# Perceiver layer on eight cores: feed-forward, zero-point, context and scaling work placed in other steps and heads

## What was changed

No operation is added or dropped and none changes its shape. The tables of steps and heads get new entries, `ff_sizes` for chunks 4 and 5 are both issued in step 0, and those for chunks 10 and 11 in step 26 and head 2. With three or more units in a step, `ff_sizes` comes ahead of the step's third unit rather than behind the last. Three heads fewer have their first bank rescaled by ScalarE, so VectorE does 14 of them where it did 11. The pieces' loads are released by other units.

```diff
--- before.py
+++ after.py
@@ -294,29 +294,29 @@
 
 
         PAIR_STEPS = UNITS // PAIRS
-        TURN_V_STEP, SCORES_STEP, TURN_KEY_STEP = 8, (10, 11), 7
-        SOFTMAX_1_STEP, EXP_STEP, SOFTMAX_2_STEP = 12, 14, 15
-        CONTEXT_STEP, HIGH_STEP, LOW_STEP = (18, 21), (18, 21), (19, 22)
-        SCORES_HEAD = {4: 3}
-        CONTEXT_HEAD = {1: (1, 1), 3: (2, 0), 7: (2, 1), 12: (3, 0), 17: (3, 1)}
-        SOFTMAX_1_HEAD, EXP_HEAD, SOFTMAX_2_HEAD = {5: 3}, {7: 3}, {8: 3}
-        POINT_STEP = {3: 2, 4: 3, 6: 4, 8: 5, 10: 6, 12: 7, 14: 8, 16: 9, 18: 10, 20: 11, 22: 12, 23: 13, 25: 14}
-
-        LOAD_UNIT = {**{2 * i - 5: i for i in range(4, 13)}, 20: 13, 21: 14, 22: 15, 23: 16}
-        POINT_HEAD = {2: 15, 7: 16, 14: 17, 18: 18, 23: 19}
-
-
-
-
-        FF_SIZE_STEP = {1: 4, 2: 5, 6: 6, 7: 7, 13: 8, 15: 9, 21: 10, 23: 11}
-
-        FF_PART_STEP = {2: (2, (0,)), 3: (2, (1, 2)), 4: (2, (3,)), 5: (2, (4, 5)), 6: (2, (6,)),
-                        8: (3, (0,)), 9: (3, (1, 2)), 10: (3, (3,)), 11: (3, (4, 5)), 13: (3, (6,)),
-                        16: (4, (0,)), 17: (4, (1,)), 19: (4, (2,)), 22: (4, (3,)), 25: (4, (4,))}
-        FF_PART_HEAD = {2: (4, (5,)), 4: (4, (6,)), 6: (5, (0,)), 9: (5, (1,)), 11: (5, (2,)), 13: (5, (3,)), 15: (5, (4,)), 17: (5, (5,)), 20: (5, (6,))}
-
-
-        SCALAR_HEADS = (0, 1, 2, 3, 4, 5, 6, 7, 8, 9, 11, 12, 13, 15, 17, 18, 20, 22, 24)
+        TURN_V_STEP, SCORES_STEP, TURN_KEY_STEP = 6, (10, 11), 5
+        SOFTMAX_1_STEP, EXP_STEP, SOFTMAX_2_STEP = 11, 14, 16
+        CONTEXT_STEP, HIGH_STEP, LOW_STEP = (19, 21), (19, 22), (20, 23)
+        SCORES_HEAD = {2: 3}
+        CONTEXT_HEAD = {4: (1, 1), 10: (2, 0), 14: (2, 1), 16: (3, 0), 20: (3, 1)}
+        SOFTMAX_1_HEAD, EXP_HEAD, SOFTMAX_2_HEAD = {3: 3}, {7: 3}, {13: 3}
+        POINT_STEP = {0: (2,), 1: (3,), 4: (4,), 6: (5, 6), 9: (7,), 15: (8, 9), 19: (10,), 20: (11,), 21: (12,), 23: (13,), 24: (14,)}
+
+        LOAD_UNIT = {2: (4, 5, 6), 3: (7,), 6: (8,), 8: (9,), 13: (10,), 14: (11,), 17: (12,), 18: (13, 14), 22: (15, 16)}
+        POINT_HEAD = {0: (15,), 6: (16,), 8: (17,), 20: (18,), 26: (19,)}
+
+
+
+
+        FF_SIZE_STEP = {0: (4, 5), 3: (6,), 5: (7,), 10: (8,), 11: (9,), 26: (10,)}
+        FF_SIZE_HEAD = {2: (11,)}
+
+        FF_PART_STEP = {0: ((2, 0), (2, 1), (2, 2), (2, 3)), 2: ((2, 4),), 4: ((2, 5),), 5: ((2, 6),), 7: ((3, 0), (3, 1), (3, 2)), 10: ((3, 3),
+                        (3, 4), (3, 5)), 12: ((3, 6),), 13: ((4, 0),), 15: ((4, 1),), 16: ((4, 2),), 17: ((4, 3), (4, 4)), 20: ((4, 5),)}
+        FF_PART_HEAD = {0: ((4, 6),), 7: ((5, 0),), 8: ((5, 1),), 15: ((5, 2),), 16: ((5, 3), (5, 4)), 23: ((5, 5), (5, 6))}
+
+
+        SCALAR_HEADS = (0, 1, 2, 4, 7, 8, 10, 13, 15, 16, 17, 18, 20, 23, 24, 26)
 
         def by_blocks(ap):
             return ap.rearrange("p (b e) -> p b e", e=MX)
@@ -909,12 +909,10 @@
                         softmax_1(pair)
                     if since == SOFTMAX_2_STEP:
                         softmax_2(pair)
-                if s in POINT_STEP:
-                    zero_point(POINT_STEP[s])
-                if s in FF_PART_STEP:
-                    c, parts = FF_PART_STEP[s]
-                    for k in parts:
-                        ff_part(c, k)
+                for i in POINT_STEP.get(s, ()):
+                    zero_point(i)
+                for c, k in FF_PART_STEP.get(s, ()):
+                    ff_part(c, k)
             rope_products(UNITS - 1)
             softmax_2(2)
 
@@ -929,12 +927,10 @@
                     softmax_1(SOFTMAX_1_HEAD[h])
                 if h in SOFTMAX_2_HEAD:
                     softmax_2(SOFTMAX_2_HEAD[h])
-                if h in POINT_HEAD:
-                    zero_point(POINT_HEAD[h])
-                if h in FF_PART_HEAD:
-                    c, parts = FF_PART_HEAD[h]
-                    for k in parts:
-                        ff_part(c, k)
+                for i in POINT_HEAD.get(h, ()):
+                    zero_point(i)
+                for c, k in FF_PART_HEAD.get(h, ()):
+                    ff_part(c, k)
                 if h not in SCALAR_HEADS:
                     scale_output(h)
             for n in range(KC):
@@ -1101,13 +1097,17 @@
 
             act.wait_ge(ratios_ready, 1)
             for s in range(STEPS):
-                for u in units(s):
+                for n, u in enumerate(units(s)):
+                    if n == 2:
+                        for c in FF_SIZE_STEP.get(s, ()):
+                            ff_sizes(c)
                     if s - u < KC - 1:
                         scale_bank(u, s - u)
                     else:
                         unit_out(u)
-                if s in FF_SIZE_STEP:
-                    ff_sizes(FF_SIZE_STEP[s])
+                if len(units(s)) <= 2:
+                    for c in FF_SIZE_STEP.get(s, ()):
+                        ff_sizes(c)
                 for pair in range(PAIRS):
                     since = s - PAIR_STEPS * pair
                     if since == TURN_V_STEP:
@@ -1121,6 +1121,8 @@
                     context_high(*CONTEXT_HEAD[h])
                 if h in EXP_HEAD:
                     exp_s(EXP_HEAD[h])
+                for c in FF_SIZE_HEAD.get(h, ()):
+                    ff_sizes(c)
                 for k in range(2):
                     if k == 1 or h in SCALAR_HEADS:
                         act.wait_ge(o_done[k], h + 1)
@@ -1204,9 +1206,10 @@
 
                 po.wait_ge(h_done[u % BANKS], KC * (u // BANKS) + g + 1)
                 load_piece(i)
-            for u, i in LOAD_UNIT.items():
-                assert i < SLOTS or u >= 2 * (i - SLOTS) + KC + 1
-                load_after(i, u, 0)
+            for u, pieces_of in LOAD_UNIT.items():
+                for i in pieces_of:
+                    assert i < SLOTS or u >= 2 * (i - SLOTS) + KC + 1
+                    load_after(i, u, 0)
             load_after(17, UNITS - 1, 0)
             load_after(18, UNITS - 1, 1)
             load_after(19, UNITS - 1, KC - 1)
```

## The program it belongs to

```python
x = x + xattn(layernorm(x), ctx_4096, Wq, bq, Wk, bk)   # 32 tokens per sequence on 257 keys
# 4-bit weights, 32 query heads, 8 key-value heads, head size 128, scale groups of 128 rows
h = layernorm(x)
q = h @ ((qw_q - 8) * repeat(scales_q, 128, axis=0))    # k and v in the same way
q, k = rope(q), rope(k)
ctx = softmax(causal(q @ k.T / sqrt(128))) @ v          # 4 query heads to one key-value head
x = x + ctx @ ((qw_o - 8) * repeat(scales_o, 128, axis=0))
h = layernorm(x)                                        # feed-forward 512 -> 1376 -> 512
gate, up = mx6(h) @ mx4(w_gate).T, mx6(h) @ mx4(w_up).T # blocks of 32 share an exponent
x = x + mx6(silu(gate) * up) @ mx4(w_down).T
```

## Where the time went without the edit

| what | value |
|---|---|
| median of 3 runs | 236.47 us (236.42 to 237.83) |
| the profiled execution | 237.7 us; its slowest core's span 235.9 us |
| spans of the 8 cores | 229.4 to 235.9 us |
| busy: PE, DVE, ACT | 176.5 us (75%), 188.2 us (80%), 156.8 us (66%) |
| ACT L1069, 144 rescalings in the projection | 58.8 us |
| ACT L1129, 98 rescalings in the output heads | 37.3 us |
| ACT L1022, 12 `ff_sizes` | 17.6 us |
| DVE L718, 12 roundings, one `ff_part` each | 19.1 us |
| DVE L755, 20 zero points | 13.7 us |
| DVE L859, 16 rotary products (others write other tiles) | 19.4 us |
| median landing of a weight piece | 6.8 us |

### Profiler output for the unedited kernel

One profiled execution on the slowest core, in us unless ns is written; L12 is line 12 of the kernel. 1 busy time (PEld: TensorE's weight loads), 2 busy tenths in 40 slices (PEclk: granted clock), 3 DMA queues, 4 the chain that ended last, 5 costly groups with the idle time before them and its releaser, 6 DMA issues.

```text
span 235.9 us, 4285 instructions; the slowest of 8 cores (229.4 to 235.9 us)
## 1 busy us (share of the span) xinstructions
PE 176.5 (75%) x1667; PEld 112.1 (48%) x1667; DVE 188.2 (80%) x279; ACT 156.8 (66%) x375; POOL 26.0 (11%) x41
## 2 busy tenths in 40 slices
PE   0329898599767856976797877649968789999852
PEld 0218684113335534744474555537836557544320
DVE  0899882736619999999999997896699895798991
ACT  2331621201399999999999999874899799653420
POOL 0200000030011000000000102000000000022860
PEclk9999999855997999999999999995999999999999
DMA  6989999959989989479526895980799406000002
GB/s 148 255 273 299 326 320 313 308 183 142 271 126 172 253 129 285 77 120 300 94 44 106 115 149 90 149 157 3 129 204 185 101 9 116 0 0 3 0 0 90
DMA packets 27587, 35.64 MB, mean 151 GB/s; under 512 B 18472, under 2 KB 18856, under 8 KB 27568
## 3 DMA queue, kind: packets, MB, share of 16 engines
q1 hardware_dynamic: 24688, 24.89, 38.3%
q0 software_dynamic: 2880, 10.49, 27.9%
HBM read 41.01 MB, written 0.52 MB: 176 GB/s over the span
## 4 chain that ended last, share of the span: by engine, by line
DVE 42%; PE 19%; SPq 16%; ACT 9%; DMA 6%; issue 5%; POOL 1%; POOLq 1%; DVEq 0%; ACTq 0%
SPq L359 7%; DVE region L859 6%; DMA region<-ctx 6%; PE ps L576 6%; PE ps L472 5%; DVE FI L718 4%; ACT ps L1069 4%; DVE WR L755 4%; SPq L361 3%; DVE region L897 3%; DVE FM L711 3%; SPq L349 2%; DVE XN L859 2%; DVE FM L727 2%; PE ps L527 2%
## 5 line engine op out<-in xcount | busy, mean ns | idle before, releaser
L499 PE MATMUL ps<-lnT,WR 128*128 128x256 f16 x384 | 54.9, 280 | 22.6 <-ACT ps L1069 18.0
L1069 ACT ACTIVATE ps<-ps,RQ 128x256 f32<-128x256 f32 x144 | 58.8, 581 | 3.4 <-PE ps L499 3.2
L499 PEld LDWEIGHTS ps<-lnT,WR 128*128 128x128 f16 x384 | 33.2, 100 | 43.0 <-ACT ps L1069 35.9
L1129 ACT ACTIVATE ps<-ps,RO 128x256 f32<-128x256 f32 x98 | 37.3, 573 | 4.8 <-PE ps L576 4.6
L576 PE MATMUL ps<-region,WR 128*128 128x256 f16 x256 | 33.5, 277 | 5.1 <-ACT ps L1129 2.9
L576 PEld LDWEIGHTS ps<-region,WR 128*128 128x128 f16 x256 | 23.1, 99 | 14.4 <-issue 8.1
L1188 POOL DMA_DIRECT2D WR<-pieces x20 | 11.3, 563 | 125.8 <-PE ps L499 75.7
L1084 ACT ACTIVATE region<-ps,SQ 128x256 f32<-128x256 f32 x48 | 23.4, 616 | 0.7 <-PE ps L499 0.7
L859 DVE TENSOR_TENSOR region<-region,CT 128x1024 f32<-128x1024 f32 x16 | 19.4, 1219 | 1.1 <-ACT region L1084 1.1
L718 DVE TENSOR_TENSOR FI<-FA,FI 128x1408 f16<-128x1408 f32 x12 | 19.1, 1617 | 0.0
L1022 ACT ACTIVATE FT<-FA 128x1408 bf16<-128x1408 bf16 x12 | 17.6, 1465 | 0.7 <-DMA FA<-ff 0.7
(11 more groups left out here) (118 smaller groups left out, 262.1 us busy)
## 6 DMA issues: line engine op xcount, KB each, us to landing
WR<-pieces POOLq DMA_DIRECT2D x20, 512.0 KB, 6.8
FA<-ff SPq DMA_DIRECT2D x12, 704.0 KB, 8.8
region<-ctx_t SPq DMA_DIRECT2D x8, 514.0 KB, 18.3
region<-ctx SPq DMA_DIRECT2D x8, 512.0 KB, 16.5
WR<-wq_t SPq DMA_DIRECT2D x1, 1024.0 KB, 12.8
WR<-wk SPq DMA_DIRECT2D x1, 1024.0 KB, 14.9
X<-x SPq DMA_DIRECT2D x1, 512.0 KB, 5.1
out<-region SPq DMA_DIRECT2D x2, 256.0 KB, 2.5
```

Source lines behind the costliest of these rows:

```text
L499: mm = pe.matmul(ps[:, PROJECT_BANK[b], m * TOK:(m + 1) * TOK], w, lnT[:, z, g], start=(g == 0 and m == 0 and z == 0), stop=(z == 1), skip ...
L1069: ins = act.activation(at, at, ACT.Identity, scale=RQ[:, g, 2 * u + m:2 * u + m + 1])
L1129: ins = act.activation(at, at, ACT.Identity, scale=RO[:, h, n:n + 1])
```

## A guess before measuring

It took ScalarE and VectorE as full in the projection and the heads as a chain of TensorE and rescalings. Projection 1.5 us longer, heads 4 us shorter: -2.5 us, so 234.0 us, range 230.5 to 238.0.

## Measured

The kernel now needs 1.7% more time.

The changed kernel takes 240.99 us (median of 4, 239.46 to 241.88) where the kernel before takes 237.07 us beside it. The ratio is 1.0169, 95% interval 1.0118 to 1.0221: slower by 1.7%, about 4 us. The rows of before were of core 5, so the place of each event is compared, not only its time of day.

What follows compares the result with a forecast made beforehand.

Steps and rivals of the forecast that it cites:

- ScalarE and VectorE are both full in the projection: Projection: ScalarE busy for 10.00 and VectorE for 9.97 us of 10 before the change.
- The projection sheds 3 us of size operations from ScalarE, but early parts and the wait for chunk 5 make it end 1.5 us later after all: Projection: 3 us off ScalarE, against step 0 held to about 66.3 us and VectorE's added early parts; end 1.5 us later.
- VectorE's early parts make rotary products late: Projection: one more VectorE part (1.6 us) and many early parts make rotary products run late and hold the moves out.
- The wait for the context subtraction before head 3 goes, and the last scores run at full clock: Output heads: TensorE's 3.23 us wait should go; with half of ScalarE's idle filled and the clock holding, about 5 us together.
- The heads get 4 us shorter, as ScalarE's idle time there fills and the clock holds: Output heads: about 5 us from waits, idle and clock, 2 us from fewer rescalings, 3 us back for two size operations.
- Three fewer rescalings of a bank give 2 us: Output heads: three fewer bank rescalings on ScalarE, 0.76 us each, give about 2 us.
- The way to the other side, a stall at steps 16 to 20 and 239 us: Projection: late zero points 8 and 9 stall TensorE, some 6 us lost against 4 gained; slower by over 1%: chance 0.18.

## Looking back

### Why the prediction was wrong

I forecast 234.0 us, a gain of 2.5 us; the change lost 1.7% (240.99 us against 237.07).

**The main cause.** The change puts ScalarE's size operation on feed-forward chunk 6 into step 3 of the projection, where it stood in step 6. The chunk has not landed then: in the changed kernel's slowest core ScalarE idles 7.32 us for it, and TensorE, which waits for ScalarE's rescalings, 8.20 us (3.9 to 8.2 us on the eight cores). In the kernel before, this one number changed to 3 gave 245.07 us (ratio 1.038). In the changed kernel with VectorE's old tables, putting the sizes of chunks 6 and 7 back brought the ratio from 1.0247 to 0.9968, 2.8% or about 6.6 us.

**A second cause hides behind it.** With the sizes alone put back the kernel still took 238.49 us (1.0098). VectorE does parts of a feed-forward pair, 6.4 us long, ahead of the rotary products that the first scores need, and TensorE waited 3.5 to 5.4 us there. VectorE's feed-forward parts and zero points were put back together, so that the parts alone do it is read from the trace. The two overlap in the changed kernel, so undoing either alone gives little or nothing (1.0098 with the sizes back, 1.0247 with VectorE's tables back); undoing both gives the time of before, 236.48 us (0.9968, 0.9920 to 1.0015). That settles where the 1.7% came from.

Point by point:

- *ScalarE and VectorE are both full in the projection.* Right, but it did not follow that time lost there stays lost. The first scores start 8.5 us later than before, measured from the first projection matmul (31.7 us before, 40.2 after, medians of the cores), and the projection ends 2.6 us later.
- *The projection sheds 3 us of size operations from ScalarE, but early parts and the wait for chunk 5 make it end 1.5 us later after all.* This step failed: the wait for chunk 6 is missing from the sum. I checked the arrival of data for the sizes in step 0 (chunk 5, against 66.3 us) and not for the one in step 3. Its load is issued when piece 2 has landed, which I had put at 71.4 us myself, and a chunk took 8.8 us to land: due at about 80 us, asked for at 71. The projection grew by 2.6 us in the median (90.5 to 93.1), and took 94.0 us on the slowest core. The wait that I did allow for is real: TensorE waits 3.2 to 6.1 us behind the two sizes in step 0. It is not the loss by itself, as it stays (2.5 to 6.6 us) in the kernel of 236.48 us, whose projection took 89.2 us.
- *VectorE's early parts make rotary products late.* Right in kind, but undersized and looked for in the wrong place. I had the stall at steps 16 to 20 from zero points 8 and 9; it is at the first scores, in step 10, and worth 1.3% once the sizes are back (1.0098 against 0.9968).
- *The wait for the context subtraction before head 3 goes, and the last scores run at full clock.* Right: 3.23 us became 0.48, and 1.96 us became 1.16. But I took 3.23 us from the slowest core; on six others the wait was 1.6 to 1.8 us. And the low clock moved rather than went: behind a gap in head 2, 16 context matmuls took 2.08 us, and 1.16 elsewhere.
- *The heads get 4 us shorter, as ScalarE's idle time there fills and the clock holds.* This step failed too. They took 49.9 us after and 49.0 before in the median. TensorE stands still 2.8 to 4.4 us in the middle of head 2 on every core, and the granted clock is 0.66 in the 10 us that follow. The gap goes with long heads: with VectorE's old tables in the changed kernel it is 1.6 us or less on seven of eight cores, and their heads took 47.2 to 48.8 us; on the eighth it is 2.56 us, and they took 51.7. The matmul behind the gap starts 2.2 to 2.8 us after a packet of instructions moved, in 37 timelines of single cores; what makes the packet late stays open. It is not the DMA transposes that started just before: begun 10 us later they left the gap at 2.0 to 3.6 us on seven of eight cores and the ratio at 1.0168. The heads took 47.3 us in the median there, so the gap need not be their only brake, and their whole account stays open.
- *Three fewer rescalings of a bank give 2 us.* Right in size: ScalarE's rescalings in the heads went from 37.3 us for 98 to 35.5 us for 92. None of it shows in the end.
- *The way to the other side, a stall at steps 16 to 20 and 239 us.* Near the time (240.99), but by luck: another mechanism acted.

The clock added a little to the waits. In the changed kernel the granted clock is 0.60 from 73 to 83 us, where TensorE was busy for 2.51 us of 10; in core 1 of the kernel before it is 0.92 there with 7.73 us busy. The two levels are 1.2 and 2.4 GHz, so 0.60 means mostly the lower one. The Trainium skill ("TensorE: Matmul & The Clock Gate", section "What's actually happening") says that the throttled state is the default and that activity releases it; the trace agrees: the clock is 0.50 from 76 to 84 us, in and right behind the wait, and 1.00 from 86 us on, with TensorE at work again. The rows price it: the 32 projection matmuls behind the wait took 6.01 us, where 16 of them at full clock took 2.51, so the low clock cost about 1 us there.

### What to carry to other kernels

Before an operation is moved earlier on an in-order engine, follow each of its waits to the load that ends it, and that load back to what lets it be issued: the sum of both is the earliest step that the operation may stand in. An operation that is early by three steps costs nothing in work and can still stop the whole pipeline. When a change moves many places at once, undo the suspects singly and together: here each hid the other, and VectorE's tables put back alone (1.0247, no better than the change) would have cleared VectorE wrongly.

### What the runs showed of the hardware that I had not expected

- TensorE stopped for 2.8 to 4.4 us between two matmuls of one bank with nothing to wait for, on all eight cores at the same instruction. In all 37 timelines of single cores in which this gap can be measured, 0.4 to 4.4 us long in five kernels, the matmul behind it starts 2.2 to 2.8 us after a packet of the instruction queue moved. In one core of the changed kernel and one of the kernel with later transposes the load queue of the weight pieces was full until then, and the packet moved as it drained. The Trainium skill ("Runtime: NRT & Kernel Launch", section "Instruction fetch mechanics") says that each engine's sequencer fetches blocks of 16 KiB over a DMA queue of its own. The profile's instruction queue has 13 packets in 0.21 MB, 16 KB each, which agrees. That the fetch ends the gap rests on this timing; that the loads delay the fetch stays an inference.
- A chunk's landing differs widely between the cores of one run. With the early size alone in the kernel before, TensorE's wait for it was 3.5 us on one core and 9.7 on another, and the spans 233.8 and 243.0 us. The slowest core sets the time, so a wait on a load costs its worst case, not its median.
- In the run with VectorE's tables and the sizes put back, the mean granted clock was 0.833 to 0.848 on four cores and 0.925 to 0.954 on the others; its slowest core, with 235.0 us, had 0.834. It is not the change's doing: in one run of the kernel before four cores had 0.833 to 0.847. I have no cause for it.
